# Bias loads spread, one shared product and identity transposes in attention's drain, shared rows added singly: cross-attention with a routed feed-forward on one core

## The edit

The first shared product (UV of tile 0) moves from the feed-forward's start into attention's step NT+4, between the router logits of tile 30 and the transposes of tile 31; its input parts, and those of tile 1, are formed at the ends of steps NT+3 and NT+4. Groups of transposes of the identity into a bank that nobody reads (`warm`) stand at four places. The 16 loads of the expert biases are issued two by two behind the input loads of shared tiles 8 to 15. At the end the hidden transposes of a tile are issued ahead of the second product of the tile before, the parts of the hidden row of tile NALL-2 lie in another buffer, and the shared rows are added to the sums one tile at a time over steps R1+7 to R1+11, in place of one quad at a time. The weight copies `high2` begin one step later.

```diff
+def hidden_of(t):
+    if isinstance(t, int) and t == NALL - 2:
+        return tuple(a[:, :, :].rearrange("p a d -> p (a d)")[:, 0:H3] for a in (uxTh, uxTl))
+    return hTh[:, :], hTl[:, :]
 def s_bank(p):
...
     sp.wait_ge(x2_ok, NT)
-    for e in range(E):
-        for i, b in enumerate((b1, b3)):
-            sp.dma_start(b13[:, e, i * H:(i + 1) * H],
-                         b[e, :].rearrange("(a h) -> a h", a=1).to_broadcast([P, H])).then_inc(b13_in, 16)
     def unit_slots(u):
         wait(sp, slots_in[u % RING], 16 * (u // RING))
         row = sp.value_load(unit_row[0:1, u:u + 1], min_val=0, max_val=(BLOCKS - 1) * P)
...
     for t in range(RING, NA):
         shared_x(t)
+        e = t - RING
+        if e < E:
+            for i, b in enumerate((b1, b3)):
+                sp.dma_start(b13[:, e, i * H:(i + 1) * H],
+                             b[e, :].rearrange("(a h) -> a h", a=1).to_broadcast([P, H])).then_inc(b13_in, 16)
     sp.wait_ge(eid_ok, 1)
     for i in range(FLIGHT):
         sp.wait_ge(scat_out[i], 16 * len(range(i, TOP * NT, FLIGHT)))
...
         for n in high_at.get(s, ()):
             high13(n // KD, n % KD)
+        t = s - (NT + 3)
+        if t in (0, 1):
+            act.wait_ge(O_ok, NT)
+            act.wait_ge(xrow_in[t], 16)
+            act.activation(uxTh[:, t, :], xrow[:, t, :], ACT.Copy).then_inc(uxTh_ok, 1)
         if s == 9:
             act.wait_ge(sw_in, 80)
             act.activation(ws13h[:, :, :], ws13[:, :, :], ACT.Copy).then_inc(sw_hi, 1)
...
-        if has(t, NALL):
+        if has(t, NALL) and not (isinstance(s, int) and s < 2):
...
-            wait(act, Y_ok, t)
-            act.activation(hTh[:, :], ps[:, 5, 0:H3], ACT.Copy).then_inc(hTh_ok, 1)
+            if isinstance(t, int) and t == NALL - 2:
+                act.wait_ge(UV_ok, NALL)
+            else:
+                wait(act, Y_ok, t - 1 if isinstance(t, int) and t == NALL - 1 else t)
+            act.activation(hidden_of(t)[0], ps[:, 5, 0:H3], ACT.Copy).then_inc(hTh_ok, 1)
         t = s - 2
         if has(t, NALL):
             p = m % 2
             wait(act, z_ok, t + 1)
             act.activation(hid[:, p, 0:H], hid[:, p, 0:H], ACT.Silu).then_inc(h_ok, 1)
-        if isinstance(s, int) and 1 <= s < 1 + E // 2:
-            high2(2 * s - 2)
-            high2(2 * s - 1)
+        if isinstance(s, int) and 2 <= s < 2 + E // 2:
+            high2(2 * s - 4)
+            high2(2 * s - 3)
         if isinstance(s, int) and 8 <= s < 8 + E - EARLY13:
             high13(s - 8 + EARLY13, 0)
             high13(s - 8 + EARLY13, 1)
...
         for n in low_at.get(s, ()):
             low13(n // KD, n % KD)
+        t = s - (NT + 3)
+        if t in (0, 1):
+            dve.wait_ge(uxTh_ok, t + 1)
+            dve.tensor_tensor(uxTl[:, t, :], xrow[:, t, :], f32(uxTh[:, t, :]), ALU.subtract).then_inc(uxTl_ok, 1)
     def low13(e, k):
         wait(dve, w13_hi, KD * e + k + 1)
...
         dve.tensor_tensor(flat[0], flat[1], f32(flat[2]), ALU.subtract).then_inc(w_lo, 1)
+    z_rows = {R1 + 7: (0,), R1 + 8: (1,), R1 + 9: (2, 3), R1 + 10: (4, 5), R1 + 11: (6, 7)}
...
         t = s
-        if has(t, NALL):
+        if has(t, NALL) and not (isinstance(s, int) and s < 2):
...
-            dve.tensor_tensor(hTl[:, :], ps[:, 5, 0:H3], f32(hTh[:, :]), ALU.subtract).then_inc(hTl_ok, 1)
+            if isinstance(t, int) and t == NALL - 2:
+                dve.wait_ge(UV_ok, NALL)
+            else:
+                wait(dve, Y_ok, t - 1 if isinstance(t, int) and t == NALL - 1 else t)
+            high, low = hidden_of(t)
+            dve.tensor_tensor(low, ps[:, 5, 0:H3], f32(high), ALU.subtract).then_inc(hTl_ok, 1)
         t = s - 1
         if has(t, NALL):
             p = (m + 1) % 2
...
                 bias = bs13[:, :].rearrange("p (a h) -> p a h", a=2)
             wait(dve, UV_ok, t + 1)
+            if isinstance(t, int) and t == 0:
+                dve.wait_ge(xn2_ok, NT)
             wait(dve, z_ok, t)
             dve.tensor_tensor(uv[:, :, :], ps[:, 1 + 2 * p:3 + 2 * p, 0:H], bias, ALU.add).then_inc(bias_ok, 1)
             wait(dve, bias_ok, t + 1)
...
                 low13(n // KD, n % KD)
-        q = s - NALL + NT // QUAD - 2 if isinstance(s, int) else -1
-        if NA // QUAD <= q < NT // QUAD - 1:
-            z0 = (q - NA // QUAD) * QUAD
-            row = sums[:, 0, q, :, :].rearrange("p a d -> p (a d)")
+        for z in z_rows.get(s, ()) if isinstance(s, int) else ():
+            q, i = divmod(NA + z, QUAD)
             dve.wait_ge(both_ok, summed(q))
-            dve.wait_ge(z_row_ok, z0 + QUAD)
-            dve.tensor_tensor(row, row, zrow[:, z0:z0 + QUAD, :].rearrange("p a d -> p (a d)"),
-                              ALU.add).then_inc(out_ok, 1)
+            dve.wait_ge(z_row_ok, z + 1)
+            last = dve.tensor_tensor(sums[:, 0, q, i, :], sums[:, 0, q, i, :], zrow[:, z, :], ALU.add)
+            if i == QUAD - 1:
+                last.then_inc(out_ok, 1)
     dve.wait_ge(lg_ok, NT)
     dve.wait_ge(O_ok, NT)
...
         t = s - 6
         if has(t, NT):
             p = par
+            if s == NT + 5:
+                warm(3)
             wait(pe, xn2T_ok, t + 1)
             for k in range(KD):
                 last = pe.matmul(ps[:, 0, 0:E], xn2T[:, p, k * P:(k + 1) * P], gateT[:, k, :],
                                  start=(k == 0), stop=(k == KD - 1))
             last.then_inc(R_ok, 1)
+        if s == NT + 4:
+            pe.wait_ge(exp_ok, NT)
+            pe.wait_ge(sw_lo, 2)
+            pe.wait_ge(uxTl_ok, 1)
+            for g in range(2):
+                last = product(ps[:, 1 + g, 0:H],
+                               lambda k, part: (uxTh, uxTl)[part][:, 0, k * P:(k + 1) * P],
+                               lambda k, part: (ws13h, ws13l)[part][:, k, g * H:(g + 1) * H], KD)
+            last.then_inc(UV_ok, 1)
         t = s - 1
         if has(t, NT):
             scores(t, (par + 1) % 2, 1).then_inc(S_ok, 1)
...
         t = s - 5
         if has(t, NT):
             p = (par + 1) % 2
+            if s >= NT + 3:
+                pe.wait_ge(exp_ok, NT)
+                warm({NT + 3: 6, NT + 4: 4}[s])
             wait(pe, xn2_ok, t + 1)
             wait(pe, lg_ok, t)
             wait(pe, xTl_ok, s + 1 if has(s, NT) else NT)
...
+        def hidden():
+            t = s - 3
+            if has(t, NALL):
+                p = (m + 1) % 2
+                wait(pe, h_ok, t + 1)
+                wait(pe, hTl_ok, t)
+                for k in range(KH):
+                    last = pe.transpose(ps[:, 5, k * P:(k + 1) * P], hid[:, p, k * P:(k + 1) * P], ident[:, :])
+                last.then_inc(H_ok, 1)
+        late = isinstance(s, int) and s > NALL
+        if late:
+            hidden()
         t = s - 4
         if has(t, NALL):
             p = m % 2
...
             product(ps[:, 6 + p, 0:D],
-                    lambda k, part: (hTh, hTl)[part][:, k * P:(k + 1) * P],
+                    lambda k, part: hidden_of(t)[part][:, k * P:(k + 1) * P],
                     lambda k, part: weights(w2s, e_y, k, part, slice(0, D)), KH).then_inc(Y_ok, 1)
...
                 last = pe.transpose(ps[:, 0, k * P:(k + 1) * P], xrow[:, m, k * P:(k + 1) * P], ident[:, :])
             last.then_inc(X_ok, 1)
-        t = s - 3
-        if has(t, NALL):
-            p = (m + 1) % 2
-            wait(pe, h_ok, t + 1)
-            wait(pe, hTl_ok, t)
-            for k in range(KH):
-                last = pe.transpose(ps[:, 5, k * P:(k + 1) * P], hid[:, p, k * P:(k + 1) * P], ident[:, :])
-            last.then_inc(H_ok, 1)
+        if not late:
+            hidden()
         t = s - 1
-        if has(t, NALL):
+        if has(t, NALL) and not (isinstance(s, int) and s == 1):
             p = (m + 1) % 2
             wait(pe, uxTl_ok, t + 1)
             wait(pe, bias_ok, t - 1)
...
     for s in range(3):
         unit_step(s, s)
+    warm(6)
     pe.wait_ge(chosen_ok, len(GROUPS) + 1)
     ranks(ps[:, 7, 0:(NREST + 1) * E], rest_chosen, NREST).then_inc(rank_ok, 1)
     unit_steps(pe, unit_step, begun=3)
```

More of the change, by code:

```diff
@@ L1239, in unit_step @@
                     wait(dve, hTh_ok, t + 1)
-                    wait(dve, Y_ok, t)
-                    dve.tensor_tensor(hTl[:, :], ps[:, 5, 0:H3], f32(hTh[:, :]), ALU.subtract).then_inc(hTl_ok, 1)
+                    if isinstance(t, int) and t == NALL - 2:
[4 more added lines that the diff above has]
+                    dve.tensor_tensor(low, ps[:, 5, 0:H3], f32(high), ALU.subtract).then_inc(hTl_ok, 1)
                 t = s - 1
```

## The computation

```python
x = x + xattn(layernorm(x), ctx, Wq, Wk, Wv, Wo, bo)        # 16 heads of 64
x = x + ffn(layernorm(x), ...)

def _expert(x, w1, b1, w3, b3, w2, b2):
    h = silu((x @ w1 + b1) * (x @ w3 + b3))                 # H = 352
    return h @ w2 + b2
def ffn(x, ...):                                            # E = 8, K = 2
    scores = softmax(xf @ gate_w.T)
    _, idx = top_k(scores + gate_b, 2)
    w = take_along_axis(scores, idx)
    rw = zeros((T, E)).at[arange(T)[:, None], idx].add(w)
    y = sum over e of rw[:, e] * _expert(xf, e)             # routed
    z = _expert(xf, sw1, sb1, sw3, sb3, sw2, sb2)           # shared
    return y + z
```

## The kernel as it stood

| | |
|---|---|
| timed, median of 3 | 704.18 us |
| profiled execution, its own time | 698.92 us |
| span of the profiled execution | 697.2 us |
| mean granted TensorE clock, whole span | 0.983 |
| busy: TensorE, VectorE, GpSimd, ScalarE | 94%, 75%, 63%, 56% |
| TensorE busy and clock, 300 to 310 us | 6.02 of 10 us, 0.91 |
| the same, 310 to 320 us | 6.76 of 10 us, 0.58 |
| the same, 320 to 330 us | 7.16 of 10 us, 1.00 |
| the same, 350 to 360 us | 10.00 of 10 us, 1.00 |
| DMA share, 320 to 330 us | 0.99 |

### Profiler output for the unedited kernel

How to read it: one execution, slowest core, us unless ns; L and a number is a source line. 1 busy time by engine, 2 the same in 40 slices (tenths; PEclk the granted TensorE clock), 3 DMA queues, 4 the chain that set the end, 5 groups by cost and what they waited for, 6 DMA issues and landing times.

```text
span 697.2 us, 16817 instructions
## 1 busy us (share of the span) xinstructions
PE 658.7 (94%) x4658; PEld 618.8 (89%) x4659; DVE 522.2 (75%) x1072; ACT 391.5 (56%) x1245; POOL 440.3 (63%) x519
## 2 busy tenths in 40 slices
PE   8988999999999999867999999999999999999994
PEld 7877898888898888857999999999999999999993
DVE  4887877889987987788998766666666666666775
ACT  4976878777787778736554443444434444444441
POOL 4835555745587777673464277767777777775295
PEclk9999999999999999988999999999999999999999
DMA  8201353255457887426621355544444444455596
GB/s 253 39 9 38 129 191 101 89 161 175 120 130 145 168 139 139 112 83 133 148 62 41 77 76 71 75 74 75 73 70 73 71 75 75 73 100 99 140 396 235
DMA packets 77044, 79.03 MB, mean 113 GB/s; under 512 B 21738, under 2 KB 70228, under 8 KB 76980
## 3 DMA queue, kind: packets, MB, share of 16 engines
q1 hardware_dynamic: 56932, 53.66, 30.0%
q0 software_dynamic: 15760, 18.96, 16.8%
q10 hardware_dynamic: 4288, 5.64, 2.4%
HBM read 47.22 MB, written 31.01 MB: 112 GB/s over the span
## 4 chain that ended last, share of the span: by engine, by line
PE 64%; DMA 10%; ACT 8%; DVE 7%; issue 5%; POOL 4%; SPq 0%; ACTq 0%; DVEq 0%; POOLq 0%
PE ps L1331 51%; DMA slots_scratch<-record,slot 7%; PE ps L1540 4%; ACT prob L816 3%; PE ps L1396 2%; PE ps L1532 2%; POOL slots_scratch L719 2%; PE ps L1377 2%; DMA xin<-in_x 1%; DVE hmax L1108 1%; PE ps L1435 1%; DMA xrow<-xn_scratch,slots 1%; PE ps L1362 1%; ACT pTh L853 1%; DMA wk_raw<-in_L_xattn_Wk 1%
## 5 line engine op out<-in xcount | busy, mean ns | idle before, releaser
L776 POOL DMA_INDIRECT acc_scratch<-yrow,slots x71 | 113.0, 1591 | 67.1 <-ACT yrow L982 55.7
L982 ACT ACTIVATE yrow<-ps,slots 128x256 f32<-128x256 f32 x71 | 33.7, 474 | 147.6 <-PE ps L1331 147.6
L1331 PE MATMUL ps<-AU,pTh 128*128 128x256 f32 x512 | 101.2, 290 | 0.0
L1254 DVE TENSOR_TENSOR uv<-ps,b 128x704 f32<-128x704 f32 x71 | 63.3, 892 | 47.1 <-PE ps L1331 47.1
L1331 PE MATMUL ps<-w13h,uxTh 128*128 x284 | 97.7, 344 | 0.0
L1331 PE MATMUL ps<-AU,xTh 128*128 128x512 f32 x256 | 95.6, 418 | 0.0
L719 POOL DMA_INDIRECT slots_scratch<-record,slot x64 | 69.1, 1080 | 38.1 <-DMA slots_scratch<-record,slot 24.9
L1331 PE MATMUL ps<-w13h,uxTl 128*128 x284 | 91.6, 323 | 0.0
L1331 PE MATMUL ps<-w13l,uxTh 128*128 x284 | 91.3, 322 | 0.0
L769 POOL DMA_INDIRECT xrow<-xn_scratch,slots x71 | 70.3, 991 | 27.3 <-issue 20.1
L1331 PEld LDWEIGHTS ps<-AU,pTh 128*128 128x128 f32 x512 | 82.3, 191 | 0.0
(11 more groups left out here) (239 smaller groups left out, 1969.4 us busy)
## 6 DMA issues: line engine op xcount, KB each, us to landing
sums<-acc_scratch SPq DMA_DIRECT2D x16, 512.0 KB, 11.4
w_raw<-in_L_ffn_w SPq DMA_DIRECT2D x16, 352.0 KB, 4.5
xin<-in_x SPq DMA_DIRECT2D x32, 128.0 KB, 2.7
xres<-in_x SPq DMA_DIRECT2D x32, 128.0 KB, 3.0
acc_scratch<-x SPq DMA_DIRECT2D x32, 128.0 KB, 2.4
xn_scratch<-xn SPq DMA_DIRECT2D x32, 128.0 KB, 2.9
xn2T_scratch<-xn2T SPq DMA_DIRECT2D x32, 128.0 KB, 4.1
xrow<-xn2T_scratch SPq DMA_DIRECT2D x32, 128.0 KB, 4.0
```

The lines of the kernel that those rows point to most:

```text
L776: pool.indirect_dma_start(acc_dram[u % 2], bass.IndirectOffsetOnAxis(ap=slots[:, u, 0:1], axis=0), yrow[:, m % YRING, :], None, compute_op ...
L982: act.activation(yrow[:, y, :], ps[:, 6 + m % 2, 0:D], ACT.Copy, scale=slots[:, bass.ds(u, 1), 1].bitcast(F32)).then_inc(y_ok, 1)
L1254: dve.tensor_tensor(uv[:, :, :], ps[:, 1 + 2 * p:3 + 2 * p, 0:H], bias, ALU.add).then_inc(bias_ok, 1)
L1331: last = pe.matmul(out, stationary(k, a), moving(k, b), start=(k == 0 and i == 0 and not begun), stop=(k == n - 1 and i == len(PARTS) - 1) ...
```

## On the chip

Slower: a run takes 0.67% more time than it did.

The changed kernel took 709.97 us (median; 703.23 to 714.69) where the kernel before took 705.59 us on the same occasion: ratio 1.0067, 95% interval 1.0042 to 1.0092. Measured again beside two of the experiments it took 704.67 us against 699.74 us, ratio 1.0059 (1.0023 to 1.0094). The forecast was 702.5 us, slightly faster; it came out some 0.7% slower. The profiled execution of the change took 711.79 us (span 710.0 us), more than its kernel's median, and that of before 698.92 us, less than its own, so the 12.8 us between the two spans overstate the change. The comparisons leave disturbed runs out; of the kernel with the drain's part alone three of twelve runs, the longest, fell out that way, so that its ratio is lower than the ratio of its medians.

The account below looks back on a forecast made before the run. TensorE was taken as nearly always busy from about 326 us, VectorE as pacing attention's drain; terms summed to -2.3 us with the clock held, -0.7 us without, taken as about -1.7 us: 702.5 us, range 699.8 to 705.0.

Parts of the forecast that it names:

- The drain: Attention's drain: VectorE, waiting 1.23 us for the first shared product, ends about 1.2 us ahead, or 0.4 behind at half clock.
- The terms on VectorE: Drain: VectorE neither waits for the product nor forms two low parts (0.43 us each); at half clock about 0.4 us behind.
- The sum: Drain and first routed rows, end nearly nil: -2.3 us with clock held, -0.7 us without, taken as about -1.7 us.
- the lateness itself: Drain: the last router logits, at 312.72 us before, come about 1.1 us later with the product at full clock.
- strongest way to a slower kernel: Drain: dropped clock through product, transposes and logits delays the router over 3 us, scatters still late: about 706 us.
- The first routed rows: First routed tile: scatters finish several microseconds sooner with bias loads thinned out, so TensorE's 1.1 us wait is gone.
- The end: Kernel's end: gain nearly nil; TensorE's tail some 2 us shorter, but GpSimd's unbroken adds and SyncE's last rows set it.

Follow-up runs that it names:

- the drain's part alone: Kernel before plus the early first shared product, its inputs and the identity transposes; bias loads and end as before: 708.66 us, ratio 1.0010 (0.9975 to 1.0045).

## Looking back

### Why the prediction was wrong

**The main cause.** The first shared product stands on TensorE ahead of the last transposes of attention and is not done when they are due, so the last router logits come late. In two profiles of the changed kernel it ran at half clock (0.50), held TensorE for 3.66 us, and moved these logits from 6.36 us behind the residual addition of tile 31, the last of attention, to 10.05 and 10.06 us. Two runs show that the delay costs time. With 18 identity transposes that nobody reads put ahead of the last transposes of the kernel before, which makes the logits 3.5 us late, the kernel was 0.39% slower (ratio 1.0039, 1.0009 to 1.0069). With the product of the changed kernel put behind the last logits, these came at 6.37 us again and the ratio fell from 1.0067 (1.0042 to 1.0092) to 1.0034 (1.0009 to 1.0058).

How the delay reaches the end is read from the traces. GpSimd is programmed to send the last 30 record scatters only after those logits, so in the changed kernel they start 3.7 us later. In the nine profiles with three scatters in flight the first routed tile starts on TensorE 8.6 to 10.6 us behind the last scatter. TensorE already waited 1.1 us for its rows; in the changed kernel it waited 6.6 us in one profile and 2.9 us in the other, and the tile started 7.3 and 4.1 us later behind the residual addition. More than the delay is in that: the 30 scatters themselves took 64.4 and 61.8 us, against 59.9 before, a length that moves from one execution to the next.

**The drain: VectorE was taken to set its pace, so that the change would win 1.2 us or lose 0.4. This step failed.** The terms on VectorE were fair: at full clock its first bias pass came 1.13 us sooner behind that residual addition (11.24 against 12.37 us), at half clock 1.18 us later, where 0.4 was forecast. The sum counted that pass alone. It charged nothing for what else hangs on the last logits, the scatters, although the lateness itself was foreseen (1.1 us at full clock, 1.4 measured; 3.7 measured at half clock). The prediction did name this path as its strongest way to a slower kernel, a dropped clock with the router over 3 us late, at 706 us, and gave a kernel slower by over 0.5% a chance of 0.08.

**The first routed rows: with the bias loads thinned out the scatters were to finish several microseconds sooner and TensorE's wait of 1.1 us for these rows to go. This step failed.** The wait grew. With the spread loads alone in the kernel before, the 30 scatters took 60.1 us against 59.9, and the time did not move (ratio 0.9987, 0.9954 to 1.0019). With the loads put back in the changed kernel it stayed slow (1.0080, 1.0055 to 1.0106). What bounds the scatters is chiefly their number in flight: with six allowed in place of three the 30 took 49.4 to 49.9 us, that wait was gone, and the kernel before became 0.5% faster (ratio 0.9947, 0.9912 to 0.9981).

**The end: almost no gain was forecast, with a tail of TensorE some 2 us shorter that GpSimd's adds would hide.** No gain came, but the reason was wrong: TensorE's tail did not get shorter, and the end grew. From the last scatter-add of a routed tile to TensorE's last product it took 40.3 us before, 44.0 in the changed kernel, and 40.2 with the adds by quads put back alone; to the end of the span 45.7 before, 46.8 and 47.3 in the changed kernel, and 45.4 with the quads back. The prediction charged nothing for VectorE's eight small adds. In steps that hold two of them, of 0.96 us each, a tile on TensorE takes 4.99 us in place of 3.33. An add of the same size that reads one side from PSUM takes 0.41 to 0.43 us in the same profile; these read both sides from SBUF while GpSimd adds. Of the slowdown this is the smaller part, a little over 1 us of some 4 to 5. The Trainium skill, in SBUF — State Buffer, section "Who interferes with whom", has a VectorE instruction with two SBUF inputs contend with a GpSimd instruction that reads SBUF, one blocking the other. The trace agrees: in that stretch the subtraction that reads one side from PSUM keeps its 0.55 us, while the input's subtraction, with both sides in SBUF, takes 0.94 to 0.96 us behind a small add, where it took 0.53 to 0.54 before the change, beside GpSimd's adds too, and 0.42 early on, when GpSimd adds nothing. Why it grew from 0.53 to 0.94 no run isolates.

**What stays open.** The product behind the logits gave back about half. Some 1 us of the rest is the tail; the other part was not isolated. The drain's part of the change put alone into the kernel before gave 1.0010 (0.9975 to 1.0045) with its three longest executions left out, and 1.0038 by the medians of all, so that this part alone costs as much as the whole change is not confirmed. Nor is it shown that the delay costs time through the scatters alone. In the run with the 18 transposes the shared tiles were as late as the routed rows (3.0 and 2.7 us), so that either could have cost the time. With six scatters in flight the changed kernel stood at 1.0013 and the kernel before at 0.9947, which leaves the whole 0.66% between them, while their medians, 701.44 and 701.62 us, taken on two occasions, leave nothing.

It is not shown either why the first product met half clock in four of the six profiles with the product ahead of the transposes and full clock in two; TensorE had waited 1.9 to 2.1 us ahead of it each time. What differs is when the clock fell. In three of the four it was 1.00 until about 309 us into the trace and fell just ahead of the product. In the two it had been down before (0.59 from 308.8 to 310.8 us in one, 0.50 from 305 to 307 in the other) and was back at 1.00 when the product began, and attention's last three tiles had lost some 1.1 us by then. In the fourth it fell twice, with the same loss, and the product ran at half clock.

### What to carry to other kernels

Ahead of filling an engine's idle stretch, ask what ends it and who hangs on the work behind it, on every engine: the idle stretch in front of the last router logits was not free to fill, since a chain of scatters that TensorE already waited for starts at these logits. Work out the filler's length at the clock that the stretch had been granted, and put it behind the urgent work where the order allows it. Before thinning out traffic for the sake of a slow chain, double the number that the chain keeps in flight: that tells in one run whether traffic or the limit sets its pace.

### What the runs showed of the hardware that was not expected

The 30 scatters of 128 records each took between 56.6 and 64.4 us with three in flight, execution by execution, and 70.4 us in the longest execution of the kernel with the drain's part alone; both the 56.6 and the 70.4 had the bias loads in one go. TensorE's wait for the first routed rows went from none to 10.9 us with it. The kernel before moved between medians of 699.74 and 705.95 us from one occasion to the next, while with six in flight the two kernels, on two occasions, stood at 701.4 and 701.6 us; that the length of the scatters makes the difference between occasions fits this but is not shown.

Eight adds of 128x256, both sides in SBUF, cost VectorE 8 x 0.96 = 7.7 us beside GpSimd's adds, while the same elements in two adds of 128x1024 cost 2 x 1.75 = 3.5 us, and GpSimd's median add was 903 ns with the small ones and 742 ns with the large.
